# Unread products on TensorE around the first key tile and ahead of the first gate tile

### What is the reference?

```python
q = x @ q_w.T                                  # 1024 -> 16 heads of 64
kv = x @ kv_w.T; k, v = kv[..., :64], kv[..., 64:]
attn = softmax(einsum('bhnwd,bnud->bhnwu', qb, kb) * 64 ** -0.5)   # inside windows of 256
out = einsum('bhnwu,bnud->bhnwd', attn, vb)    # back to (tokens, 1024)
x = layernorm(x + out @ proj_w.T + proj_b)
gate = x @ (w_gate / 127).T                    # 1024 -> 3072, int8 values
up = x @ (w_up / 127).T
x = layernorm(x + (silu(gate) * up) @ (w_down / 127).T)
```

### What does the change do?

A helper runs `n` products into one PSUM bank, each of which starts a new sum, so that nothing is kept of the one before; the later step that owns the bank starts a new sum as well. It is called in four places: 6 products between the two halves of the first key tile, 4 behind that tile, 7 ahead of the last transposes of chunk 0, and 5 behind them. Each has 512 columns and multiplies the identity with data that has already landed.

```diff
+            def busy(n, out, rhs):
+
+                for _ in range(n):
+                    t.matmul(out, identB[:, :], rhs, start=True, stop=True)
...
                     for k in range(DC):
+                        if c == 0 and k == 4:
+                            busy(6, bank(3), xbuf(0)[:, 0, :])
                         if k % 4 == 0:
                             wait_x(c, k // 4 if c == 0 else 0)
                         mm = t.matmul(bank(b)[:, 0:CT], wkv_sb[:, k, :], xbuf(c)[:, k, :],
                                       start=k == 0, stop=k == DC - 1)
                     mm.then_inc(full[b], 1)
+                    if c == 0:
+                        busy(4, bank(3), xbuf(0)[:, 0, :])
...
                 elif kind == "x2T":
                     _, c, ti = step
+
+                    if (c, ti) == (0, NTC - 1):
+                        busy(7, bank(4), wp_sb[:, 0, 0:512])
                     claim(("x2T", c, ti), 7)
                     t.wait_ge(s_out, out_n["LN1", c, ti])
...
                     mm.then_inc(full[7], 1)
+                    if (c, ti) == (0, NTC - 1):
+                        busy(5, bank(4), wp_sb[:, 0, 0:512])
```

### What did one profiled run look like?

One profiled execution on the slowest core, in us unless ns is written; L12 is line 12 of the kernel. 1 busy time (PEld: TensorE's weight loads), 2 busy tenths in 40 slices (PEclk: granted clock), 3 DMA queues, 4 the chain that ended last, 5 costly groups with the idle time before them and its releaser, 6 DMA issues.

```text
span 740.7 us, 12158 instructions; the slowest of 8 cores (737.4 to 740.7 us)
## 1 busy us (share of the span) xinstructions
PE 714.6 (96%) x4072; PEld 334.6 (45%) x4072; DVE 401.5 (54%) x821; ACT 254.9 (34%) x763; POOL 103.4 (14%) x204
## 2 busy tenths in 40 slices
PE   5999988999999999999999999999999999999996
PEld 3444443444444444444444444444444444444442
DVE  0577854777676233777774334877683324443223
ACT  1465632454453112445452113445351112111012
POOL 6001001112011001112021011111120102111000
PEclk8999999999999999999999999999999999999999
DMA  8999702435445102636254014336144105444011
GB/s 127 170 190 292 288 28 115 143 115 156 130 126 151 38 29 86 227 115 186 71 143 144 28 58 174 140 115 188 65 134 127 55 31 179 163 142 143 0 58 57
DMA packets 23674, 91.21 MB, mean 123 GB/s; under 512 B 2624, under 2 KB 2624, under 8 KB 22592
## 3 DMA queue, kind: packets, MB, share of 16 engines
q0 software_dynamic: 18864, 73.67, 35.4%
q1 hardware_dynamic: 4608, 16.52, 5.8%
q10 hardware_dynamic: 144, 0.26, 0.1%
HBM read 62.39 MB, written 8.39 MB: 96 GB/s over the span
## 4 chain that ended last, share of the span: by engine, by line
PE 90%; DVE 4%; issue 2%; DMA 1%; ACT 1%; POOL 1%; DVEq 0%; POOLq 0%; ACTq 0%
PE ps L421 49%; PE ps L579 21%; PE ps L536 8%; PE ps L504 4%; PE ps L519 3%; PE ps L488 3%; DMA hbuf<-wq 1%; PE ps L590 1%; DVE nm L645 1%; PE ps L546 1%; ACT eb L775 1%; PE ps L448 1%; DVE rb L607 1%; DVE eb L657 1%; DVE at L664 0%
## 5 line engine op out<-in xcount | busy, mean ns | idle before, releaser
L421 PE MATMUL ps<-xb,wgu_sb 128*128 128x512 bf16 x1536 | 342.4, 380 | 1.2 <-DVE xb L679 1.2
L421 PEld LDWEIGHTS ps<-xb,wgu_sb 128*128 128x128 bf16 x1536 | 146.1, 98 | 181.6 <-issue 13.0
L579 PE MATMUL ps<-wdres,hbuf 128*128 128x512 bf16 x720 | 159.1, 379 | 0.0
L775 ACT ACTIVATE eb<-ps,nm 128x256 bf16<-128x256 f32 x256 | 117.8, 472 | 93.9 <-DVE nm L645 93.9
L688 DVE SCALAR_TENSOR_TENSOR tb<-tb,ps 128x512 f32<-128x512 f32 x96 | 65.7, 685 | 87.9 <-ACT tb L798 87.9
L579 PEld LDWEIGHTS ps<-wdres,hbuf 128*128 128x128 bf16 x720 | 69.6, 98 | 82.6 <-issue 1.2
L798 ACT ACTIVATE tb<-ps 128x512 f32<-128x512 f32 x96 | 57.1, 599 | 104.7 <-PE ps L421 104.6
L756 ACT ACTIVATE x2s<-rb,ln 128x1024 bf16<-128x1024 f32 x31 | 35.6, 1149 | 161.7 <-DVE ln L612 161.7
L865 POOL DMA_DIRECT2D wgu_sb<-wgu x96 | 54.5, 572 | 242.3 <-PE ps L421 238.6
L645 DVE TENSOR_REDUCE nm<-ps 128x4 f32<-128x1024 f32 x64 | 77.8, 1215 | 4.4 <-PE ps L488 4.3
L693 DVE SCALAR_TENSOR_TENSOR hbuf<-tb,ps 128x512 bf16<-128x512 f32 x96 | 66.0, 688 | 23.6 <-PE ps L421 16.5
(11 more groups left out here) (75 smaller groups left out, 339.9 us busy)
## 6 DMA issues: line engine op xcount, KB each, us to landing
wgu_sb<-wgu POOLq DMA_DIRECT2D x96, 512.0 KB, 3.5
rb<-xtm SPq DMA_DIRECT2D x16, 512.0 KB, 6.2
rb<-brep POOLq DMA_DIRECT2D x16, 512.0 KB, 5.5
y<-rb SPq DMA_DIRECT2D x15, 512.0 KB, 2.6
wdres<-wd POOLq DMA_DIRECT2D x3, 2048.0 KB, 16.6
hbuf<-wq POOLq DMA_DIRECT2D x8, 256.0 KB, 14.4
wpsb<-wp POOLq DMA_DIRECT2D x2, 1024.0 KB, 40.5
xb<-xfc POOLq DMA_DIRECT2D x2, 512.0 KB, 8.4
```

The source lines that it names most:

```text
L421: last = t.matmul(out, lhs, rhs, start=i == 0, stop=i == len(pieces) - 1, tile_position=tpos)
L579: mm = t.matmul(bank(b + n)[:, 0:512], H_v[:, k, ti * 128:(ti + 1) * 128], wd_sb[:, k, n * 512:(n + 1) * 512], start=k == 0, stop=k == HC - 1)
L775: ex = s.activation(e_sb[:, u % NE, x, :], bank(b + h)[:, wt * 256:(wt + 1) * 256], AF.Exp, bias=nm_sb[:, u % 4, x:x + 1], accum_out=sums_ ...
```

### How long did it take before?

| | before |
|---|---|
| time, median of 3 runs | 742.59 us (742.14 to 742.79) |
| profiled execution, its own time | 742.45 us |
| span of that execution, slowest core (core 1) | 740.7 us |
| spans of cores 0 to 7 | 737.8, 740.7, 737.4, 738.4, 740.2, 739.6, 738.2, 739.6 us |
| mean granted clock of cores 0 to 7 | 0.996, 0.991, 0.996, 0.996, 0.991, 0.993, 0.996, 0.993 |
| TensorE busy | 714.6 us (96%) |
| VectorE, ScalarE, GpSimd busy | 401.5, 254.9, 103.4 us |
| chain of waits, share of TensorE | 90% |

### What was predicted before the run?

TensorE was taken to bound the kernel, busy 96% of the span. All cores were expected near 736 to 737.5 us, core 1's 740.7 falling about 3.4: 742.6 - 3.4 = 739.2 us, range 737.4 to 741.4.

### Faster or slower?

About level: a run takes 0.42% less time than it did.

The time fell from 742.59 to 739.4 us. The ratio of after to before is 0.9958, with a 95% interval of 0.9946 to 0.9970: faster by 0.42%, or about 3.1 us of 742.6. Executions in which the cores of a die showed a much lower mean clock (one of six after: cores 0 to 3 at 0.889 to 0.924, 812 us) are left out of every time, mean and ratio in this document.

A forecast was written before the change was run, and what follows sets the result against it.

The forecast's parts named there:

- a condition: At the first key and gate tiles: the gains of 2.9 and 1.4 us hold if the clock stays up.
- 4.3 us (2.9 and 1.4): On core 1, clock kept up: first two query tiles give back 2.9 us, the first gate tile 1.4 us.
- The clock stays up: Around the first key tile and ahead of the first gate tile: filled waits, no fall of the granted clock to 0.50.
- Two places, two gains: First two query tiles, at half speed for about 5.8 us, give back 2.9 us; the gate tile gives back 1.4 us.
- The slowest core sets the time: Over all cores: those that kept their clock at the gate tile gain 1 to 2 us; core 1 falls about 3.4 us.
- the sum: Core 1's 740.7 us falls by about 3.4 us, so 742.6 - 3.4 = 739.2 us.
- The misfit: Products nearly fit the waits on core 1; cores whose query weights come sooner lose up to 0.9 us in the second place.
- One step: At the later query tiles: little of the gain should be lost to loads, as none waits for its weights.

### Why was the prediction right?

The main cause of the measured outcome is TensorE's clock. In its waits for loads and for the layer norm the engine did nothing, and inside them or just behind them its granted clock fell from 1.00 (2.4 GHz) to 0.50 (1.2 GHz) for 3.4 to 6.8 us. With the waits filled by products that nobody reads, it stays at 1.00 on all eight cores, and the two tiles behind the waits run at full speed: 1.89 us each on core 1, where they took 3.57 and 3.27 us. The time fell from 742.59 us to 739.4 us (ratio 0.9958). The prediction of 739.2 us had the mechanism and the size. That filled waits keep the clock up stood in it as a condition, which no row of the kernel before showed; the runs show it.

That the number was met to 0.2 us is partly luck. From the start of the first query tile to the end, core 1 needed 725.1 us before and 720.9 us after, 4.2 us less, near the 4.3 us (2.9 and 1.4) that were forecast for its slow tiles. But in the execution after that tile started 1.3 us later (16.85 against 15.58 us), since the second half of x came later, so that its span fell by only 2.9 us (740.7 to 737.8). Over the eight cores the start moved by 0.1 us on average.

Point by point:

- **The clock stays up.** The first query tile and the first gate tile take 1.89 us on every core after, and no slice of 1 us around them is below 1.00. The Trainium skill, on its page "TensorE: Matmul & The Clock Gate" (Part 1: The HAM clock gate), says that the gate which follows the engine's activity has two states only, half rate by default and full rate when the engine is busy; the slices of 1 us of these traces agree, at 1.00 or 0.50 except where a change falls inside a slice.
- **Two places, two gains.** With only the products around the key tile the kernel took 741.04 us, ratio 0.9978; with only those ahead of the gate tile 740.76 us, ratio 0.9971. Both together give 0.9958. No later wait swallows either part: from the start of the first gate tile to the end a core needs 615.7 to 615.9 us when it keeps the clock there and 617.1 to 617.7 us when it loses it, in every kernel. The forecast was 1.4 us for the gate tile, and on core 1 that tile took 3.27 - 1.89 = 1.38 us less; by the intervals just told the whole loss there is 1.2 to 2.0 us. For the first two query tiles the forecast was 2.9 us, from a slow stretch on core 1 read as 5.8 us. Slices of 0.2 us put it at about 6.8 us, to 21.2 us and not 20.3, with the wait for the weights inside it, and the two tiles gave back (3.57 - 1.89) + (2.82 - 1.90) = 2.6 us.
- **The slowest core sets the time.** This step carried the sum. Over 17 executions of the kernel before, the mean of all cores was 738.71 us and the mean of the slowest 740.98 us; over five of after, 737.00 and 737.62 us. The average core gains 1.7 us, the slowest 3.4 us, as forecast. In the kernel before, 37 of 136 readings of a core have a mean clock of 0.992 or less, and in 16 of 17 executions the slowest core was one of them. In the profiled execution the two cores with such a reading, 1 and 4, had lost the clock in both places, at the key tile for 6.8 us. That the slowest cores of the other executions, of which no trace is kept, did so too is inferred from their mean clock. After, none of 40 readings is below 0.997.
- **It is not the 22 instructions.** With the same products cut to 64 columns the waits stayed nearly empty, six of eight cores fell to 0.50 at the key tile and two at the gate tile, and the time was 741.47 us, ratio 0.9983 (0.9969 to 0.9996). By the middle of the interval more than half of the gain was gone; its lower end leaves three quarters of it.
- **The misfit was within what was allowed.** The forecast allowed up to 0.9 us where the four products behind the key tile meet weights that have landed. On core 1 after, those weights landed at about 16.3 us (issued at 4.5 us, 11.8 us on the way), when the four, begun at 15.99 us, were still running, and the first query tile starts at 16.85 us. So they cost about 0.5 us there, and by the same working 0 to about 0.6 us on the eight cores. Where the weights land before the four begin, the cost would be 16.85 - 15.99 = 0.86 us; no core of this execution shows that.
- **One step was not quite right.** The prediction argued that little would be lost to loads since no later query tile waits for its weights. The next key tile, of chunk 1, needs its own 1 MB of x, and that load comes too late after the change on four of eight cores, by 0.18 to 0.54 us; before only one core waited there, 1.09 us, and that was the one that had kept its clock at the key tile. With the products ahead of the gate tile alone, one core that kept its clock (4) also waited 0.29 us for the weights of its second query tile. On core 3 after the full change, in the timeline of TensorE:

```profile
34.47 1.89 PE L455 MATMUL ps<-xb,x2s 128*128 128x512 bf16 x8 [0.54 <-DMA xb<-xfc]
```

What is left of the spread between cores, 736.1 to 737.8 us, is mostly the start of the first query tile, 15.15 to 16.85 us, which follows the first loads. A core's span less that start is 720.8 to 721.4 us on all eight (737.8 - 16.85 = 720.9 on core 1), where before it was 721.9 to 725.1.

### What carries over to other kernels?

Look at the granted clock in slices of about 1 us behind every wait of TensorE, on all cores: the slow clock can cost nearly as much again as the waits (on core 1 before, 2.6 us behind waits of 2.12 and 0.98 us around the key tile). Where the wait cannot be removed, products on data already there, sized by the trace to just fill it, can keep the clock up, as they did here; check that what follows is not held up by a load that was in time only because TensorE was slow. When the metric is the slowest of eight cores, an effect that hits some cores by chance can be worth more than its average: here 3.4 us against 1.7.

### What did the runs show of the hardware that was not expected?

The same wait does not always cost the clock. At the first gate tile the waits were 1.67 and 1.15 to 1.16 us on all eight cores before; five fell to 0.50 and three stayed at 1.00. Core 6 kept 1.00 at the key tile and ran the first query tile in 1.89 us, then lost the clock at the gate tile. Two rows of that core's timeline, before:

```profile
15.04 1.89 PE L421 MATMUL ps<-xb,hbuf 128*128 128x512 bf16 x8 [0.67 <-DMA hbuf<-wq]
...
120.91 2.89 PE L421 MATMUL ps<-xb,wgu_sb 128*128 128x512 bf16 x8 [1.16 <-DVE xb L679]
```

Its wait for the second half of x, 2.06 us, was the shortest of the eight cores. But the length of that wait does not decide either. With the products ahead of the gate tile alone, and so none around the key tile, core 4 waited 2.55 us and kept 1.00, and core 7 waited 2.02 us and fell to 0.50. Their rows, core 4 first:

```profile
13.55 1.02 PE L453 MATMUL ps<-xb,x2s 128*128 128x512 bf16 x4 [2.55 <-DMA xb<-xfc]
15.17 1.89 PE L421 MATMUL ps<-xb,hbuf 128*128 128x512 bf16 x8 [0.60 <-DMA hbuf<-wq]
...
14.53 1.86 PE L453 MATMUL ps<-xb,x2s 128*128 128x512 bf16 x4 [2.02 <-DMA xb<-xfc]
16.20 3.60 PE L421 MATMUL ps<-xb,hbuf 128*128 128x512 bf16 x8
```

The Trainium skill's page "TensorE: Matmul & The Clock Gate" (Part 1: The HAM clock gate) says that the monitor behind the clock runs freely and is not reset when a kernel starts, so that the moment of a change varies from run to run. The case agrees as far as it goes: which cores show the lower mean clock differs between executions of the same kernel, and the moment when it falls around the key tile differs by core, between about 13.2 us (core 4) and 16 us (core 5) before. No run here varied that moment by itself.
